# Softmax row sums of two cross attentions: from a VectorE reduction to the accumulating output of ACT's exponentials

**Profile.** One profiled execution on the slowest core, in us unless ns is written; L12 is line 12 of the kernel. 1 busy time (PEld: TensorE's weight loads), 2 busy tenths in 40 slices (PEclk: granted clock), 3 DMA queues, 4 the chain that ended last, 5 costly groups with the idle time before them and its releaser, 6 DMA issues. The chain is left out here.

```text
span 3767.7 us, 53766 instructions
## 1 busy us (share of the span) xinstructions
PE 3536.7 (94%) x21504; PEld 2329.0 (62%) x21504; DVE 2358.2 (63%) x3793; ACT 1733.0 (46%) x3865; POOL 1977.0 (52%) x555
## 2 busy tenths in 40 slices
PE   7997999999999999999999679997999999988997
PEld 6884544444444444444444268885788888866776
DVE  5555877777777777777775257774544333324777
ACT  2110666666666566666666336555211111115665
POOL 0001899999999999999999512222000000002444
PEclk9996999999999999999999789998999999999999
DMA  5654202020020202012000221102200000012211
GB/s 198 220 190 117 62 23 68 21 59 23 15 68 21 68 24 59 21 26 66 12 24 7 73 83 57 68 35 76 79 23 27 35 29 23 12 61 88 68 60 66
DMA packets 115725, 221.96 MB, mean 59 GB/s; under 512 B 5725, under 2 KB 22109, under 8 KB 112402
## 3 DMA queue, kind: packets, MB, share of 16 engines
q1 hardware_dynamic: 110962, 209.59, 18.0%
q10 hardware_dynamic: 4512, 8.91, 0.7%
HBM read 134.08 MB, written 83.89 MB: 58 GB/s over the span
## 5 line engine op out<-in xcount | busy, mean ns | idle before, releaser
L546 POOL TENSOR_TENSOR b_added<-b_added,b_probs 128x2048 f32<-128x2048 f32 x320 | 1466.5, 4583 | 60.9 <-ACT b_probs L712 23.8
L725 DVE TENSOR_REDUCE b_part_max<-b_psum 128x1 f32<-128x512 f32 x2048 | 1253.5, 682 | 388.4 <-PE b_psum L613 383.4
L712 ACT ACTIVATE b_probs<-b_psum 128x512 f32<-128x512 f32 x2048 | 1043.2, 619 | 674.8 <-PE b_psum L628 663.4
L613 PE MATMUL b_psum<-b_k_stack,b_q_stack 96*128 96x512 f32 x2048 | 886.7, 440 | 46.4 <-DMA b_k_stack<-k_hi_scratch 26.9
L628 PE MATMUL b_psum<-b_q_stack,b_k_stack 98*128 98x512 f32 x2048 | 797.2, 408 | 7.0 <-ACT b_probs L712 4.1
L613 PEld LDWEIGHTS b_psum<-b_k_stack,b_q_stack 96*128 96x128 f32 x2048 | 393.9, 192 | 447.9 <-DVE b_part_max L725 192.9
L638 PE MATMUL b_psum<-b_probs,b_v 128*32 128x512 f32 x4096 | 509.2, 604 | 0.0
L628 PEld LDWEIGHTS b_psum<-b_q_stack,b_k_stack 98*128 98x128 f32 x2048 | 387.4, 190 | 166.3 <-ACT b_probs L712 124.3
L1480 ACT ACTIVATE m_relu<-m_psum,m_b 128x512 f32<-128x512 f32 x128 | 88.3, 690 | 543.3 <-PE m_psum L115 537.2
L1393 POOL TENSOR_TENSOR m_rstd<-m_veps,minus_half 128x4 f32<-128x4 f32 x8 | 11.5, 1440 | 565.1 <-DVE m_veps L1508 565.1
L1539 DVE CAST m_hidden_hi<-m_relu 128x512 fp32r<-128x512 f32 x128 | 54.4, 425 | 346.6 <-ACT m_relu L1480 346.6
(11 more groups left out here) (208 smaller groups left out, 5235.6 us busy)
## 6 DMA issues: line engine op xcount, KB each, us to landing
b_q_stack<-q_hi_scratch SPq DMA_DIRECT2D x64, 256.0 KB, 4.4
b_k_stack<-k_hi_scratch SPq DMA_DIRECT2D x16, 1024.0 KB, 13.3
a_xin<-x ACTq DMA_DIRECT2D x8, 1024.0 KB, 9.8
xn_scratch<-a_xn SPq DMA_DIRECT2D x8, 1024.0 KB, 6.3
q_hi_scratch<-a_qThi SPq DMA_DIRECT2D x8, 1024.0 KB, 4.0
q_lo_scratch<-a_qTlo SPq DMA_DIRECT2D x8, 1024.0 KB, 6.2
k_hi_scratch<-a_kThi SPq DMA_DIRECT2D x8, 1024.0 KB, 5.1
k_lo_scratch<-a_kTlo SPq DMA_DIRECT2D x8, 1024.0 KB, 10.8
```

The costliest lines, as they stand in the source:

```text
L546: pool.tensor_tensor(total, first_term, probs[g % PBUF][:], ALU.add).then_inc(adds, 1)
L613: pe.matmul(psum[:, UNIT_BANKS + n % UB, :], qst[s % QBUF][0:STACK, h, t * P:(t + 1) * P], kst[b][0:STACK, h, c * 512:(c + 1) * 512], star ...
L712: act.activation(probs[g % PBUF][:, h, :], psum[:, SCORE_BANKS + n % SB, :], ACT.Exp, scale=SCALE).then_inc(exped, 1)
L725: dve.tensor_reduce(part_max[s % 2][:, u // CHUNKS, u % CHUNKS:u % CHUNKS + 1], psum[:, UNIT_BANKS + n % UB, :], AX.X, ALU.max).then_inc(u ...
```

**Timings so far.**

| | before |
|---|---|
| median of 3 runs | 3772.98 us (3770.44 to 3776.72) |
| profiled execution: time, span | 3769.47 us, 3767.7 us |
| PE busy | 3536.7 us (94%) |
| VectorE (DVE) busy | 2358.2 us (63%) |
| ACT busy | 1733.0 us (46%) |
| GpSimd (POOL) busy | 1977.0 us (52%) |
| exponentials of d run | 2226.6 to 2598.0 us |
| exponentials of g run | 3419.4 to 3739.4 us |

**Task.**

```python
# layer 0: x is (2, 2048, 512), context is (2, 77, 512), 16 heads of 32
q = _ln(x, g_sa, b_sa)
q = q + _mha(q, q, q, sa_wq, sa_wk, sa_wv, sa_wo)      # self attention
q = _ln(q, g_qca, b_qca)
k, v = _ln(context, ...), _ln(context, ...)
q = q + _mha(q, k, v, ca_wq, ca_wk, ca_wv, ca_wo)      # cross attention "d"
h = _ln(q, g_out, b_out)
x = q + relu(h @ ffn_w1.T + ffn_b1) @ ffn_w2.T + ffn_b2
# layer 1: cross attention "g" of the same context, with biases, residual and layer norm
#   in each: softmax over the 77 context rows
scores = jnp.einsum('bhqd,bhkd->bhqk', qh, kh) / jnp.sqrt(jnp.float32(dh))
attn = jax.nn.softmax(scores, axis=-1)
o = jnp.einsum('bhqk,bhkd->bhqd', attn, vh)
```

**Change tried.** Each of the 16 exponentials of a tile also writes the sum of its 77 outputs into its column of `row_sum`. VectorE's reduction over the 128 x 16 x 77 probabilities is gone, with the semaphore wait behind it; its reciprocal reads the sums from ACT. The places of all events in the lists of the engines stay.

```diff
@@ cross_attention, ACT
                     for h in range(GROUP):
                         head = j * GROUP + h
                         last = act.activation(probs[i % PBUF][:, head, :], psum[:, S_BANK + h, j * CTX:(j + 1) * CTX],
-                                              ACT.Exp, bias=shift[:, head:head + 1], scale=SCALE)
+                                              ACT.Exp, bias=shift[:, head:head + 1], scale=SCALE,
+                                              accum_out=row_sum[i % PBUF][:, head:head + 1])
                     last.then_inc(exped, 1)
@@ cross_attention, VectorE
                 elif kind == "soft":
                     dve.wait_ge(exped, KC * (i + 1))
-                    soft.link(dve.tensor_reduce(row_sum[i % PBUF][:], probs[i % PBUF][:], AX.X, ALU.add))
-                    soft.settle()
                     dve.reciprocal(row_inv[i % PBUF][:], row_sum[i % PBUF][:]).then_inc(inverted, 1)
```

**Effect.** Run time went up by 1.1%.

The kernel after the change takes 3815.98 us (3814.86 to 3816.87), before 3772.6 us in the same comparison: the ratio is 1.0111, interval 1.0099 to 1.0123. It is slower by 43 us.

A forecast was written before the change was run, and what follows sets the result against it. The prediction took PE to set the pace before the change and a full ACT to bound g after it. It summed +40 us in g and +32 in d, less 2, to about 3843 us, range 3788 to 3935.

The forecast's parts named there:

- The strongest way to the other side: On ACT, the read-out hides in the overlap, under 30 ns a head; VectorE's freed 1.43 us shortens waits: 3768 us.
- the loss of all overlap: Exponentials on ACT no longer overlap, 0.55 us a head; ACT needs over 12 us a tile in both stages: about 3930.
- The read-out, put at 0.22 us: On ACT, one more slot for each head before the next exponential can reuse the accumulator: 3.5 us a tile.
- ACT is full, so the tile becomes 11.3 us in g: Cross attention g: ACT's work reaches 10.35 us in a 10.06 us tile; 32 tiles at 1.25 us more, +40 us.
- The exponentials of d end 1.7 us ahead of the next scores: Cross attention d: with that lead, about 1 us a tile of ACT's added time comes through, +32 us.
- The absence of VectorE's sum gives at most 5 us: Both stages: removing 1.43 us a tile, 64 times, gives little; exponentials do not wait for it and PE's idle bounds it.

**Why the prediction was right, and which of its terms were not.**

**The cause.** The kernel became 43 us slower because each of the 16 exponentials of a tile is followed on ACT by a separate read of the accumulator, and in 29 of the 64 tiles (the gated ones) the exponentials stand in a closed loop: scores, row maxima, exponentials, next scores, around one set of four PSUM banks. With the read-outs in these 29 tiles alone the kernel took 3818.4 us, with them in the other 35 alone 3759.8, with none 3761.6, with all 3816.0. The read-outs cost 54 us; leaving out VectorE's sum gives back 8 to 10. (The runs with read-outs in some tiles or in none have no sum on VectorE either.)

**Direction and mechanism.** Slower, because ACT needs an added slot for each head and the next scores wait for the last exponential: that held. PE's waits for the exponentials ahead of the scores rose from 13.0 to 50.8 us. The strongest way to the other side, a read-out hidden in the overlap at under 30 ns, did not happen; neither did the loss of all overlap.

**The read-out, put at 0.22 us: wrong by more than two.** It was sized as another slot like an exponential's. The exponentials start 0.30 us apart after and 0.21 before, so a read-out costs 0.09 us, 1.44 us for a tile and not 3.5, although it is recorded as 0.24 us long. The Trainium skill, page "VectorE: DVE Perf Modes", section "Two Vector instructions with no wait between them", says of VectorE that an operation with an accumulator output is two instructions, the main one and an accumulator read; the trace shows the same form on ACT, 512 pairs in each stage.

**"ACT is full, so the tile becomes 11.3 us in g": the wrong limit.** ACT was busy 75% of g and 71% of d after the change. By busy time alone, 6.85 + 1.44 = 8.3 us of ACT's work in a 10.06 us tile of g would have cost nothing. What counted was latency in a loop, tile by tile: of four tiles of g, those of 7.33 and 8.70 us became 8.80 and 10.2 or more, and the other two, with about 5 us from the last exponential to the next scores, mostly stayed at 12.39 and 14.33. The forecast had seen this wait, but as an addition to a full ACT and as an even 1.25 us on each of the 32 tiles of g. It had called the wait 0.5 us at worst; the trace before has 13 such waits in g, most of 0.1 to 0.5 us and the longest, at the stage's start, of 3.9.

**How far the number is luck.** In g the forecast was +40 us, and 35.3 were measured (over 31 periods, 1.14 each). That they lie so near is luck: a read-out priced 2.4 times too high was mostly swallowed by idle time of ACT, 3.5 us shrinking to 1.25 a tile, while of the real 1.44 us most came through, because the tiles that count had no slack. With the right price the forecast's own limit, a full ACT, would have given g nothing. The whole came to +43 us and not +70.

**"The exponentials of d end 1.7 us ahead of the next scores": one lead for unlike tiles.** The trace before has 0.12 us in every fourth tile and mostly 2.7 to 5 in the others (the mean is 2.6; one tile, in the first half, has 1.7). So d's share was +9.1 us net (376.65 against 367.52 from first to last scores), where 32 was forecast.

**"The absence of VectorE's sum gives at most 5 us": too low.** It gives 9.8 us (3771.4 to 3761.6 with the sum alone left out), in d: from first to last scores d fell by 8.5 us and g by 0.1. The forecast had argued that the exponentials do not wait for the sum, because it stands behind their maxima; it did not ask about the maxima of the next tile. In one tile of most halves VectorE ran without a gap from the sum through a 4.34 us subtraction to the next maxima, so PE's loop went through VectorE there; that tile fell from 15.12 to 13.67 us. That PE is busy 97% of a stage (362.57 of 374 us of d) bounds such a gain, but does not say that it is near nil.

**How 54 us come together.** From the kernel with neither read-outs nor VectorE's sum to the one after, the times between the scores of a gated tile and the next scores grew by 15.7 us in d and 31.8 in g, those behind the other tiles by 1.9 and 3.6, 53 us in all. The 27 gated times at 1.45 us are 39. The rest is mostly a knock-on through PE's clock. In g the tile that took 8.70 us before now took 10.15 us in three halves and 11.65 to 11.70 in three others, and the one behind it 14.33 us or, behind two of the 10.15s, 16.50. Windows of the kernel after over the first tile of a half and then the next one, for two halves, with the granted clock third from the end of each row:

```profile
3699.80:3711.50 11.70, 10.23 (x112) 9.15 (x112) 5.11 (x8) 9.21 (x41) 2.31 (x2) 0.85 0.24 92
3711.50:3725.80 14.30, 12.81 (x118) 10.06 (x118) 8.82 (x17) 9.33 (x40) 4.58 (x3) 1.00 0.23 74
3559.10:3569.30 10.20, 8.58 (x112) 7.53 (x112) 5.10 (x8) 8.78 (x41) 2.38 (x2) 1.00 0.27 101
3569.30:3585.80 16.50, 15.68 (x119) 12.29 (x119) 8.82 (x17) 9.28 (x40) 4.58 (x3) 0.79 0.35 130
```

In five of these six halves one of the two tiles is 1.5 to 2.2 us longer than in the quickest half, and each time the granted clock in it was 0.85 or 0.79 and PE was busy longer for the same work. In one half the second tile had 0.88 as well and stayed at 14.3 us, so slack can take up such a stretch. Closer around the start of a slow first tile (3607 on) and a quick one (3654 on):

```profile
3607.00:3610.00 3.00, 3.00 (x45) 2.92 (x46) 2.46 (x4) 1.44 (x3) 0.06 (x1) 0.82 0.02 5
3610.00:3613.00 3.00, 3.00 (x18) 3.00 (x17) 0.55 (x1) 2.21 (x4) 2.25 (x1) 0.62 0.00 0
...
3654.00:3657.00 3.00, 2.89 (x49) 2.84 (x50) 2.36 (x4) 1.58 (x4) 0.22 (x1) 1.00 0.00 0
```

Both follow a wait of PE of 2.0 us for the exponentials. After one of them the granted clock was 0.82 and then 0.62, which is the 1.2 GHz level for a part of each stretch, and sixteen transposes took 2.90 us; after the other it stayed at 1.00, the 2.4 GHz level, and they took 1.97. Before the change these waits were 0.54 us at the same place. The insides of stage g, without its first and last tiles, before and then after:

```profile
3431.00:3733.00 302.00, 285.19 (x3119) 234.89 (x3117) 220.72 (x334) 205.92 (x664) 135.54 (x65) 1.00 0.17 58
3442.00:3756.00 314.00, 283.94 (x2897) 234.71 (x2895) 156.68 (x283) 236.20 (x1070) 124.20 (x60) 0.95 0.15 55
```

Without the stage's ends the granted clock was 1.00 before and 0.95 after. Over the whole of g it went from 0.98 to 0.94, and PE's busy time from 299.4 to 314.8 us for the same work. That those drops come from the longer waits is argued from this, not isolated: no run changed the clock alone.

**Is it ACT's time or the accumulator?** ACT's time. With no accumulation and no sum on VectorE, but about as much time of copying on ACT ahead of the exponentials, the kernel took 3826.75 us. With the copies behind the exponentials it took 3797.3: the gated tiles were nearly spared, but ACT's next copy, which VectorE waited for, was late in another tile. ACT had one place where added time costs nothing, inside the exponentials of the 35 tiles with slack; not any place.

**What to carry to other kernels.**

Before adding time to an engine that is half idle, find for each tile of the period which wait ends last, since one figure for unlike tiles hides that one in four has no slack and the next has five microseconds. An accumulating output on ACT costs nothing where the instructions have slack ahead of the next use of their buffer, as in 35 of the tiles here; in the loop that frees the buffer every read-out counts, and for 16 short rows of 77 in each tile they added 43% to the pitch. One read-out for a long row should weigh less; no run here tried it. A sum taken from a busy engine is worth what it takes from the loops that run through that engine, here 10 us of 91 us of its time.

**What the runs showed of the hardware.**

The accumulating output of an ACT instruction appears as an instruction of its own, 192 ns at the shortest and about 0.24 us at the median, and costs 0.09 us in a chain: exponentials of 128x77 out of PSUM start 0.21 us apart without it and 0.30 us with it. The Trainium skill, page "ScalarE: Activation LUTs", section "What ACT_TABLE_LOAD costs", has back-to-back activations overlap by about 93 ns; here an exponential with a median of 0.37 us starts every 0.21, an overlap of 0.16, so the measurement decides. And an idle time of PE of about 2 us, alike in two tiles, was followed by the 1.2 GHz level in one and by the 2.4 GHz level in the other, a difference of 1.5 us for the tile.
